# Layer 0's chunk outputs with channels on partitions, summed in an SBUF image; B and C projected transposed; layer 1's convolution in place

## The diff under test

Step a projects B and C of each strip transposed (states on partitions) into an image that stays in SBUF, and only dt and a second copy of B go with the tokens. It also moves one tap from TensorE to VectorE and one from VectorE to ScalarE and GpSimd, and writes the skip term into an output image in SBUF. Step b takes its score product from the B and C image, makes the outputs with channels on partitions by carries and mixed heads that accumulate in one bank, and adds them to the output image; tokens are fetched four steps ahead and decay rows come from SBUF. Step c reads the image in place. In layer 1 the norm's mean is taken with a centring matrix, and the convolution reads an image without a rim and writes where the projection of the next step reads. The core of the diff:

```diff
+NTK, AHEAD = 10, 4
-PE_TAPS = 3
+PE_TAPS = 2
...
-    def a_tokens(m, q):
-        for j in range(3):
-            pe.transpose(pb[:, j * 128:(j + 1) * 128], K.XJ[j][:, qs], K.IDENT)
-        for j in range(3):
-            t = mm(pb2[:, 0:140], K.XJ[j][:, qs], K.wxp[:, j, :], j == 0, j == 2)
+    def a_tokens(m, p):
+        if p < 4:
+            for j in range(3):
+                pe.transpose(pb[:, j * 128:(j + 1) * 128], xj[:, j, qs], K.IDENT)
+            for j in range(3):
+                t = mm(pb[:, 384:460], xj[:, j, qs], K.wxp[:, j, 0:76], j == 0, j == 2)
+        else:
+            at = 76 + 128 * (p - 4)
+            for j in range(3):
+                t = mm(pb[:, :], K.wxp[:, j, at:at + 128], xj[:, j, :], j == 0, j == 2)
...
     def b_prepare(u, hf):
-            for g in range(3):
-                mm(pb[32 * g:32 * g + 32, 0:128], tk[:, 0:32], K.IDENT, True, True)
-            pe.transpose(pb[0:32, 128:256], tk[:, 32:64], K.IDENT).then_inc(S["b_cbT"], 1)
+            if k:
+                for w in range(2):
+                    t = mm(pb[64 * w:64 * w + 64, 0:128], K.BCC[rows, 0, 2 * c + w, :], K.BCC[rows, 1, 2 * c:2 * c + 2, :], True, True)
+            else:
+                t = mm(pb[:, 0:128], K.BC[rows, 1, c * 128:(c + 1) * 128], K.BC[rows, 0, c * 128:(c + 1) * 128], True, True)
...
+        if hf:
+            for half, r in itertools.product(range(2), range(4)):
+                g = min(max(r - k, 0), 2)
+                q = (k * 6 + 2 * g + half) * 128
+                t = mm(pb[32 * r:32 * r + 32, 256 + 128 * half:384 + 128 * half], rl[0:32, 1, 0:32], rl[0:32, 0, q:q + 128],
+                       True, True)
...
     def b_out(u, p):
-            for g, at in enumerate((0, 256, 384)):
-                t = mm(pb[:, g * 128:(g + 1) * 128], cc[:, at:at + 128], K.HS[k], True, True)
-            for h in range(6):
-                t = mm(py[:, h * 64:(h + 1) * 64], mx[:, h * 128:(h + 1) * 128], x[h], True, True)
+            for g in range(3):
+                r, at = 32 * (g + k), slice(g * 128, g * 128 + 128)
+                if g:
+                    pe.wait_ge(*X.at("b_carry", 2 * u + g))
+                for o in (0, 64):
+                    t = mm(py[o:o + 64, at], K.HS[k][c % 2][r:r + 32, o:o + 64], ee[r:r + 32, 768 + 2 * o:896 + 2 * o], True, False)
+                if g < 2:
+                    t.then_inc(S["b_carry"], 1)
+                for o in (0, 64):
+                    h = 2 * g + o // 64
+                    t = mm(py[o:o + 64, at], x[h], ee[:, h * 128:(h + 1) * 128], False, True)
...
-        tt(d, d, K.NEGB[:, :].unsqueeze(1).to_broadcast([128, 3, 128]), ADD).then_inc(S["b_causal"], 1)
+            tt(d, d, K.NEGB[:, :].unsqueeze(1).to_broadcast([128, 6, 128]), ADD).then_inc(S["b_causal"], 1)
+    def b_mix(u, p):
+        tt(e, e, x, MUL).then_inc(S["b_ce"], 1)
+            t = stt(new[rows, at], old[rows, at], K.AT[rows, u, half:half + 1], pb[rows, 128 + 64 * half:192 + 64 * half], MUL, ADD)
-            tt(yo, yo, X.bank(("b.out", u, 1))[:, 0:384], ADD).then_inc(S["b_ysum"], 1)
+    def b_add(u, p):
+        if k:
+            y, py = K.YC[:, :, 2 * c:2 * c + 2, :], py.rearrange("p (j w h) -> p j w h", j=3, w=2)
+        else:
+            y, py = K.Y[:, :, c * 128:(c + 1) * 128], py.rearrange("p (j t) -> p j t", j=3)
+        tt(y, y, py, ADD).then_inc(S["b_ysum"], 1)
...
-            act(cc[0:32, 0:256], pb[0:32, 0:256], ACT.Copy)
-            act(cc[32:64, 256:384], pb[32:64, 0:128], ACT.Copy)
-            act(cc[64:96, 384:512], pb[64:96, 0:128], ACT.Copy).then_inc(S["b_cb"], 1)
+            act(K.EE[u % 3], K.PU[:, u % 2, :], ACT.Exp).then_inc(S["b_exp"], 1)
...
+            po.tensor_scalar(K.Y[:, j, strip(i)], K.XJS[i % 2][:, strip(j)], DV0[:, 12 + j:13 + j], 1.0, MUL, MUL).then_inc(S["a_skip"], 1)
...
-            for w in range(2):
-                dma(K.RL[c % 2][32 * w:32 * w + 3, w, :],
-                    K.spd[w, :, c * 12:c * 12 + 12, :].rearrange("a h t -> a (h t)"), f"rows{c % 2}")
+            for w, split in enumerate((K.SB_, K.SL)):
+                for a in range(3):
+                    dma(K.RL[c % 3][32 * w + a:32 * w + a + 1, w, :], split[rows, a, c // 8 * 128:c // 8 * 128 + 128], f"rows{c % 3}")
+        if u + AHEAD < 64:
+            fetch_tokens(u + AHEAD)
-        dma(ycol[c] if k else K.y0d[0, c * 128:(c + 1) * 128, :], K.YO[u % 4], f"yo{u % 4}")
...
-            for q in range(4):
-                t = pe.transpose(pb[:, q * 128:(q + 1) * 128], K.Y0[:, q * 384 + j * 128:q * 384 + (j + 1) * 128], K.IDENT)
-            po.tensor_tensor(K.Y0, K.Y0, K.Y1, ADD).then_inc(S["c_ysum"], 1)
+        tt(y, y, K.T0[:, m % 3, :], MUL).then_inc(S["c_yr"], 1)
...
-            mm(pb[0:96, :], K.M96[:, :], K.XS[i % 2][:, 512:1024], True, True).then_inc(S["mean"], 1)
+            mm(pb[0:96, :], K.C96[:, :], K.XS[i % 2][:, 512:1024], True, True).then_inc(S["mean"], 1)
+            for n, tap in enumerate((4, 0, 1, 2, 3)):
+                rows, part = tap_part(K.YE[:, j], i, tap, pb)
+                t = mm(part, K.DG1[:, j * LATE_TAPS + n, :], rows, n == 0, n == LATE_TAPS - 1)
-        dma(K.C1[:, :, part], K.xcd[:, :, part].rearrange("j p n -> p j n"), "image")
```

More of the change, by code:

```diff
@@ L54, in e_steps_before @@
 def e_steps_before(m):
-    return 24 * (NTAP - PE_TAPS) + sum(6 if q < 2 * EARLY else 9 - LATE_TAPS for q in range(m))
+    return 24 * A_MORE + sum(6 if q < 2 * EARLY else 9 - LATE_TAPS - 1 for q in range(m))
 def e_silus(i):
@@ L150, in layer0 @@
         yield from self.step("b.setup")
-        yield from self.woven(64, "b.fetch", None, "b.prepare", "b.mix", "b.out", "b.store")
+        yield from self.woven(64, "b.fetch", None, "b.prepare", "b.mix", "b.out", "b.add")
     def projection(self):
@@ L200, in order @@
     for n, step in enumerate((("e.begin", 0, 0), ("e.begin", 0, 1))):
[L201 to L205, removed]
+        mlp.insert(mlp.index(("c.gate", 0, 3)) + 1 + n, step)
+    mlp_end = mlp.index(("c.mlp2", 7, 4)) + 1
     rows, conv = listed(Order.projection), listed(Order.convolution)
@@ L250, in emptied @@
     if name == "b.prepare":
[L251 to L257, removed]
+        return [("b_state", i + 1), ("b_exp", i + 1)] if p == 0 else [("b_exp", i + 1)]
+    if name == "b.out" and p:
+        return [("b_ysum", i + 1)]
+    if name == "c.gate" and p < 3:
+        return [("c_silu", 3 * i + p + 1)]
     if name == "c.outp":
@@ L267, in emptied @@
         return [("e_ipb", 1)]
-    if name in ("e.ln", "g.mean") and p == 0:
-        return [("xm", (i + 1) * (2 if name[0] == "g" else 1))]
+    if name == "g.mean" and p == 0:
+        return [("xm", 2 * i + 2)]
+    if (name, p) == ("e.ln", 0):
+        return [("e_xn", i + 1)]
     if (name, p) == ("e.ln", 2):
@@ L276, in emptied @@
     if name == "e.conv" and p in (0, 4) and e_taps(i):
-        return [("half", 2 * i + p // 4 + 1)]
+        return [("taps", 2 * i + p // 4 + 1)]
     if name == "f.project" and i % 2 == 0 and p < 2:
@@ L305 @@
     "pe_bank": {"b": 64, "s": 2 * BY_POOL[NU]}, "act_copy": {"b": 64, "s": 2 * BY_POOL[NU]},
[L306 to L308 removed]
+    **{f"ring{j}": {"b": 16 * sum(1 + u % 2 for u in range(j, 64, 5)), "s": 16 * len(range(j, NU // 2, ND)) if j < ND else 0}
+       for j in range(5)},
     "weights": {"a": 32, "b": 16, "d": 48, "e": 16, "f": 48},
[L310 removed]
+    "rim": {"a": 1, "d": 1},
     "diag": {"a": 3 * PE_TAPS, "e": 2 * LATE_TAPS},
[L312 removed]
+    "taps": {"a": 24, "e": 16}, "side": {"a": 24, "e": 2 * EARLY}, "conv": {"a": 24, "e": 2 * (8 - EARLY)},
     "half": {"a": 24, "e": 16}, "silu": {"a": 8, "e": e_silus(7)},
[1 row of a table removed]
     "var": {"g": 8, "e": 8}, "vr": {"g": 8, "e": 8}, "rstd": {"g": 8, "e": 8},
[1 row of a table added]
     "xin0": {"a": 64, "d": 64}, "xin1": {"a": 64, "d": 64},
@@ L382, in take_banks @@
                     bank = NP + 2 + step[2] // 4
+                elif step[0] == "e.ln" and step[2] == 0:
+                    bank = NPRE
                 elif tail and step[0][0] == "e":
@@ L404, in take_banks @@
             if step == ("s", 0, 0):
-                self.given_back = [last[bank] for bank in range(NP, NPRE)]
+                self.given_back = [last[bank] for bank in range(NP, NPRE + 1)]
                 last.update({bank: self.at("s_scan", NU, "s") for bank in range(NP, NPRE)})
@@ L464, in __init__ @@
         self.xTd = dram("xTd", (2, 96, L))
[L465 to L469, removed]
+        self.tkd = dram("tkd", (L, 460))
         self.x1d = dram("x1d", (2, 96, L))
@@ L491, in __init__ @@
         self.M96 = sb("M96", [96, 96])
+        self.C96 = sb("C96", [96, 96])
         self.M192 = sb("M192", [96, 96])
@@ L577, in __init__ @@
         self.c3 = PX[0:96, 2304:2432]
[L581 to L585, removed]
+        br = Memory(self.BRS, NBR * 4 * 1024)
+        self.YE = SC[0:96, 0:2 * L].rearrange("p (j y x) -> p j y x", j=2, y=64)
+        self.XN = [br(512, 96) for _ in range(2)]
```

(156 more changed lines are left out.)

572 lines of the change are left out of this document (240 added, 332 removed), and 2 rows, old and new, of the table SHARED.

## The program it belongs to

```python
# layer 0, x: (8, 64, 64, 192), INNER 384, K 2 directions, N 32 states, 6 heads of P 64 each
xl, z = split(x @ W_in.T)
xc = silu(depthwise_conv3x3(xl) + conv_b)
xs = stack([xc by rows, xc by columns])
B, C, dt = split(einsum('bkdl,kcd->blkc', xs, x_proj_weight))
dt = softplus(dt + dt_bias); da = exp(dt * A)
h = da_t * h + (dt_t * x_t) * B_t;  y_t = h . C_t        # one state per head and direction
y = y + Ds * x
yr = y0 + transpose(y1)                                  # sum of the two directions
out = x + (yr * silu(z)) @ W_out.T
x = out + silu(out @ W1.T + b1) @ W2.T + b2
# layer 1, first steps of its scan half
xr_n = layer_norm(x[..., 96:]); xi, z = split(xr_n @ in_proj.T)
xi = silu(depthwise_conv3x3(xi) + conv2d_b)              # then four directions of a scan with 16 states
```

## The kernel as it stood

| what | value |
|---|---|
| time, median of 3 executions | 2500.37 us (2477.03 to 2504.01) |
| profiled execution: its own time is this span of its slowest core | 2461.5 us (the other cores 2434.1 to 2460.5) |
| busy TensorE, VectorE, ScalarE, GpSimd | 1849.5, 1713.1, 1236.4, 1458.2 us |
| first and last mixing of a chunk (GpSimd, line 1836) | 231.7 and 545.9 us |
| first product of the layer 1 scan (GpSimd, line 1905) | 1026.6 us |

### One profiled run, no edit

One profiled execution on the slowest core, in us unless ns is written; L12 is line 12 of the kernel. 1 busy time (PEld: TensorE's weight loads), 2 busy tenths in 40 slices (PEclk: granted clock), 3 DMA queues, 4 the chain that ended last, 5 costly groups with the idle time before them and its releaser, 6 DMA issues. The chain is left out here.

```text
span 2461.5 us, 29707 instructions; the slowest of 8 cores (2434.1 to 2461.5 us)
## 1 busy us (share of the span) xinstructions
PE 1849.5 (75%) x9684; PEld 843.8 (34%) x9778; DVE 1713.1 (70%) x1468; ACT 1236.4 (50%) x2228; POOL 1458.2 (59%) x782
## 2 busy tenths in 40 slices
PE   7973898975999979577676675665687787757768
PEld 3552777762334323222221211111222222213325
DVE  3662444442222436478988999999999999889994
ACT  4542344330224456477765766654554544545542
POOL 1213555452010102288977888878898888879882
PEclk9995888796989989788988888786888898978877
DMA  3434222225222112566666566567646566686652
GB/s 97 148 122 53 93 91 92 86 90 165 79 68 80 55 52 75 139 180 171 175 170 163 151 175 156 142 187 161 153 116 159 150 150 162 154 186 160 159 152 80
DMA packets 174832, 319.98 MB, mean 130 GB/s; under 512 B 34220, under 2 KB 91800, under 8 KB 174680
## 3 DMA queue, kind: packets, MB, share of 16 engines
q1 hardware_dynamic: 174680, 318.07, 48.6%
HBM read 226.31 MB, written 91.68 MB: 129 GB/s over the span
## 5 line engine op out<-in xcount | busy, mean ns | idle before, releaser
L1905 POOL TENSOR_TENSOR SC<-SC,BRS 128x1024 f32<-128x1024 f32 x384 | 901.4, 2360 | 210.9 <-PE PY L691 106.4
L1747 DVE TENSOR_TENSOR_SCAN SC<-SC,CR,PU 128x1024 f32<-128x1024 f32 x245 | 575.0, 2347 | 63.3 <-ACT SC L1094 33.2
L691 PE MATMUL PU<-PTS,SELB 128*128 128x512 bf16 x594 | 216.7, 442 | 362.3 <-DVE SC L1747 328.0
L1094 ACT ACTIVATE SC<-SC,A 128x1024 f32<-128x1024 f32 x329 | 375.3, 1142 | 139.3 <-DMA SC<-dld 139.1
L1519 DVE TENSOR_TENSOR PU<-PU,BRS 128x1024 f32<-128x1024 f32 x329 | 397.9, 1210 | 36.8 <-PE PU L691 36.6
L691 PE MATMUL PY<-SC,CB 128*32 128x256 f32 x3072 | 281.2, 448 | 3.2 <-ACT YS L1094 3.0
L691 PE MATMUL PU<-RA,RB 128*128 128x64 f32 (+3 forms) x774 | 224.2, 440 | 32.0 <-DVE RA L1519 28.4
L691 PEld LDWEIGHTS PU<-PTS,SELB 128*128 128x128 bf16 x658 | 52.1, 103 | 547.8 <-issue 540.8
L1747 DVE TENSOR_TENSOR_SCAN SC<-SC,PU 128x1024 f32<-128x1024 f32 x84 | 192.1, 2287 | 34.9 <-ACT SC L1094 24.9
L1836 POOL TENSOR_TENSOR RB<-RA,RB 128x768 f32<-128x768 f32 x64 | 116.1, 1815 | 155.7 <-issue 115.5
L691 PE MATMUL PB<-RA,PX 96*128 96x512 f32 x288 | 167.6, 672 | 2.5 <-issue 1.9
(11 more groups left out here) (302 smaller groups left out, 3115.5 us busy)
## 6 DMA issues: line engine op xcount, KB each, us to landing
SC<-dld SPq DMA_DIRECT2D x192, 512.0 KB
BRS<-bcd SPq DMA_DIRECT2D x64, 512.0 KB, 9.4
PTS<-ptd SPq DMA_DIRECT2D x288, 64.0 KB, 4.2
ptd<-RA SPq DMA_DIRECT2D x22, 576.0 KB, 4.4
y0d<-RA SPq DMA_DIRECT2D x64, 192.0 KB, 7.1
RA<-y0d SPq DMA_DIRECT2D x16, 768.0 KB, 6.3
yd<-YS SPq DMA_DIRECT2D x96, 128.0 KB, 3.9
tkd<-RB SPq DMA_DIRECT2D x32, 262.0 KB, 2.7
```

Source lines behind the costliest of these rows:

```text
L691: return nc.tensor.matmul(out, w, x, start=start, stop=stop, skip_group_check=True)
L1094: return ac.activation(out, in_, f, **kw)
L1747: v.tensor_tensor_scan(h, a, x, 0.0 if first else K.CR[:, gi:gi + 1], MUL, ADD).then_inc(S["s_scan"], 1)
L1905: po.tensor_tensor(K.HC[:, w % NHC, :], K.H[:, w % NH, :], K.BR[:, (w // 24) % NBR, 1, w % 2, :], MUL).then_inc(S["s_mulC"], 1)
```

## On the chip

New time over old: 1.0547, so slower.

| | before | changed |
|---|---|---|
| time, median of 4 executions | 2488.7 us (2466.4 to 2504.0) | 2604.4 us (2603.2 to 2618.8) |
| profiled execution, slowest core | 2461.5 us | 2603.0 us (the others 2576.6 to 2598.4) |
| first mixing of a chunk by GpSimd | 231.7 us | 244.7 us |
| last mixing of a chunk | 545.9 us | 739.7 us |
| first product of layer 1's scan | 1026.6 us | 1155.3 us |

The kernel became slower: ratio 1.0547, interval 1.0513 to 1.0581. The three marks place it. Up to the first mixing +13.0 us; the chunk loop takes 495.0 us in place of 314.2, +180.8; from the last mixing to the first scan product 415.6 in place of 480.7, -65.1; what follows +12.8.

The account below looks back on a forecast made before the run. The gain was bounded by the first 1000 us, ahead of the untouched scans, with TensorE carrying most stages. Terms +12, -12, -25, -13 and -20 summed to -58 us: from 2500.4 to about 2438 us, range 2390 to 2485.

Parts of the forecast that it names:

- The step that failed: Chunk loop: tokens fetched four steps ahead end nearly all of TensorE's 42.8 us of waits, extra products give much back: -25 us.
- The strongest way to the other side: Chunk step grows by 1.3 us (+83), projection +22, other stages -45: 2560 us; slower by over 1% had chance 0.06.
- Convolution and projection: Stage before chunk set-up: one tap less -22 us, B and C images +45, about half the net showing: +12 us.
- Set-up: Before the chunk loop: HBM trips of dt and decay rows go, first tokens are fetched early: -12 us.
- Hand-over, gate and MLP: After the chunk loop: resident weights and no awaited outputs -13 us; 96 transposes and some waits fewer -20 us.
- The terms outside the loop: Projection +12 us, set-up -12, hand-over -13, gate and MLP -20; layer 1's in-place convolution near neutral.
- The scans: From about 1000 us on: untouched by the change, so no gain was expected there.

## Looking back

### Why the prediction was wrong

The forecast was 2438 us, 2390 to 2485, faster. The kernel took 2604.4 us, 5.5% more than before. (The forecast's terms add up to -58 us, which from 2500.4 is 2442 us; the last 4 us have no term.)

**The main cause.** The chunk loop grew from 314.2 to 495.0 us, and two things share it. First, the new step leaves TensorE's clock at 1.2 GHz for the whole loop (granted clock 0.50 from 244 to 746 us; 0.88 in the loop before). Its carries, which bring in the state from before the chunk, use 32 rows and 64 columns of the array, and its outputs 128 rows and 64 columns. With the order changed so that TensorE never waited, it was busy for all of 300 us and the clock was still 0.50. With the same number of products issued at the full 128 x 128 it was 0.80 to 0.87, although TensorE then waited 2.0 us in each step. With two full-size products of 512 columns added to each step it rose to 1.00, and the kernel took 2496.1 us with more work in it. Second, the score product of a unit is written to the bank in which the state of the unit two before it lies until VectorE has emptied it, and TensorE waits 1.3 to 1.8 us for that in each step. Outputs issued ahead of that product took the wait away and the loop fell by 105.8 us, the kernel from 2604.4 to 2517.4 us.

In numbers per step: TensorE's own work is about 4.0 us at 2.4 GHz (a step of the kernel with two products added, less the 1.9 us of these) and 6.2 us at 1.2 GHz (the kernel with the order changed), so the clock is worth 2.2 us a step, or some 137 us over the 63 steps between the first mixing and the last; the wait is worth 105.8 us by the run without it. Against the 5.0 us of a step before, a step without the wait and at the full clock would be 1.0 us shorter, or some 62 us over the loop. 137 + 106 - 62 gives 181 us, where 180.8 were measured. The sum closes whatever TensorE's own work at the full clock is; how it splits between the 137 and the -62 us rests on the 4.0 us, an estimate, as no run had both the full clock and no wait without added work. Nor are the 62 us all work removed: of the 5.0 us of a step before, TensorE was busy for 4.4 (280.0 us over 64 steps), at a clock of 0.88. Neither cost explains the loss by itself: with the wait gone and the clock at 0.50 the loop took 389.2 us, and on a core with the clock at 1.00 throughout and the wait kept, filled with added products, 373.8, both above 314.2.

**The step that failed** is the one that took -25 us for the chunk loop. It set the waits of TensorE for tokens (42.8 us) against somewhat more products, to which it gave no number, and took both at the times of the kernel before. The token waits did go: no transfer ends a wait of TensorE between 300 and 500 us. It never asked at what clock the new products would run. It also said that VectorE and ScalarE keep room. They do, VectorE is busy for 157 of 502 us, but room is a share of time and the wait is one of order: the two short updates that free the bank (0.47 us together) stand behind 1.5 to 2 us of other work in VectorE's queue, and TensorE stands still meanwhile.

**The strongest way to the other side** was put at 2560 us, by 1.3 us a step, because narrow tiles would not overlap and waits of TensorE on itself would drain it. The step grew by 2.9 us, and for other reasons. Narrow tiles do overlap: with 64 columns and 128 rows 24 records of 128 moving columns took 2.83 us at a clock near 0.5, 0.12 us each. Four records of 512 columns took 1.98 us at the full clock, so that one of 128 columns at half of it would take 0.25 us by itself (an estimate). The waits of TensorE on itself were still in that block. What costs time in the block besides the clock is the change of form between carry and output, some 0.16 us six times: with carries 128 rows deep the block fell from 3.81 to 2.83 us and the kernel from 2604.4 to 2545.1 us.

**Convolution and projection** was put at +12 us: one tap less on TensorE, the new images of B and C more, and half of the difference hidden in TensorE's idle time. dt (the step sizes) was ready for its bias at 217.5 us in place of 181.2, +36 us. The matmuls came as counted (the images 43.6 us, the taps 46.4 for 67.1 us). The missed term is VectorE, which does as many taps (products of the convolution with one weight per channel) as before but took 106.4 us for the 96 in place of 82.9, beside a GpSimd that is busy 92.2 us of the stage (45.4 before). Four taps of VectorE without and four with instructions of GpSimd beside them, one of which is shown, in the changed kernel:

```profile
121.26 3.11 DVE L1525 SCALAR_TENSOR_TENSOR T<-RA,V,T 128x512 f32<-128x512 f32 x4
...
129.68 5.28 DVE L1525 SCALAR_TENSOR_TENSOR T<-RA,V,T 128x512 f32<-128x512 f32 x4 [4.59 <-POOL T L1802]
...
131.71 1.60 POOL L1802 TENSOR_TENSOR T<-T,PX 128x512 f32<-128x512 f32 x1
```

A tap that no instruction of GpSimd overlaps takes 752 ns in both kernels. Before, 27 of the 96 were overlapped, at a mean of 1151 ns; now 51 are, at a mean of 1424 ns, and that is the whole of the 23.5 us. Whether these are the whole of the 24 us by which the stage exceeds its forecast was not tested.

**Set-up** of the chunk loop was put at -12 us, for trips through HBM that go: from the point at which dt is ready for its bias to the first mixing it takes 27.2 us in place of 50.5, -23.

**Hand-over, gate and MLP** were put at -13 and -20 us, for weights already there, 96 transposes less and shorter waits: together they came to -65.1 us. TensorE is busy 24.1 us of the first 25 where it had 9.5. Over the whole of these stages it is busy for 361.7 of 409 us where it was 387.3 of 474, so that its busy time fell by 25.7 us and its idle time by 39.4. The clock between 771 and 1000 us is 1.00, where it was 0.92 and 0.90 in the gate and MLP before; that was not foreseen, and is not explained by a run. The terms outside the loop were forecast at -33 us together and came to -52. That these lie near each other is luck in part: the projection missed by +24 us, the set-up by -11 and the last stages by -32.

**The scans** are untouched, and from their first product to the end the eight profiles give 1428 to 1466 us, so that the +12.8 us there means nothing.

### What to carry to other kernels

The same block of 24 records took 3.81 us at 1.2 GHz and 2.27 us at 2.4, and the granted clock changed with what the loop was made of: when a change turns full-size products into ones of 32 rows or 64 columns, price the step at both levels of the clock. For every bank that is used again, ask what stands ahead of the instruction that frees it in the queue of the engine that does so, not whether that engine has time; an order that puts independent products before the waiting one may be all it needs (here 106 us). An average clock near 0.5 over hundreds of microseconds is worth a run with a few full-size products added, which shows what the steps take at the higher clock; mind that added products may lie under a wait, as they did here, and that their gain then does not add to that of an order without the wait.

### What the runs showed of the hardware

- With TensorE busy for 300 us on end, in products of 32 or 128 rows by 64 columns for the most part, the granted clock stayed 0.50 on all eight cores (the ends of matmuls are modelled, so that short gaps between them do not show). The Trainium skill, "TensorE: Matmul & The Clock Gate", section "What's actually happening", says that the clock gate follows how busy the engine has been and that activity releases it. By busy time alone that loop should have run at 2.4 GHz; the measurement differs, and decides. The loop with full-size products, busy for 75% of the time, was granted 0.80 to 0.87.
- Neither 64 columns at 128 rows (0.53) nor 128 columns with 32-row carries (0.50) brought the clock up, and both loops had the wait in them, at 77% and 86% busy.
- VectorE and GpSimd slow each other in the projection. VectorE's update with two float32 inputs of 128 x 512 in SBUF took 752 ns where no instruction of GpSimd overlapped it (median of 69 in the kernel before and of 45 in the changed one), and a mean of 1151 (27) and 1424 ns (51) where one did, up to 1857. The Trainium skill, "SBUF — State Buffer", section "SBUF: two separate sides", says that such an operation of VectorE, with two inputs in SBUF, and one of GpSimd that reads SBUF use one port pair, which the one that starts first holds for its whole instruction; the trace agrees.
- VectorE's sum of 128 x 384 from PSUM into the image took 0.54 us for units by rows and 0.99 us for units by columns, which read and write the image with a stride of 64 elements; in every other step the 0.99 us stands in the chain that frees the bank.
